# Attention with a top-k mask: key blocks ordered by halves of the queries, products by the block

### Which function is being tuned?

```python
x = L0_attn_x
h = layernorm(x)
q, k, v = (split_heads(h @ W + b) for W, b in ((Wq, bq), (Wk, bk), (Wv, bv)))
scores = einsum('bhnd,bhmd->bhnm', q, k) / sqrt(32)
threshold = top_k(scores, 512)[0][..., -1:]
scores = where(scores < threshold, -1e9, scores)
out = einsum('bhnm,bhmd->bhnd', softmax(scores), v)
x = x + merge_heads(out) @ Wo + bo
x = x + ffn(layernorm(x))      # a gated channel mix of x and x shifted by one row
```

### What does the change do?

The 16 blocks are made in another order: all eight key tiles for the first 512 queries, then all eight for the second 512 (before, both halves of a key tile one after the other). So the first eight blocks need only the first four drops. VectorE's program now has drops 0 to 3, evacuations 0 and 1, the reduction of the flag, drop 4, evacuation 2, drop 5, evacuation 3, the flag and `exact`, then drop 6, evacuation 4, drop 7, evacuation 5. Each evacuation also waits until the drop of its tile is done. The ring of exponentials has 8 buffers, not 4, and the product with the values is done and signalled for each block, not for two at a time. TensorE makes scores 2 and 3 after the first two blocks, and scores 4 to 7 after the first four products.

```diff
@@ -633,7 +633,7 @@
         aug_parts = sb("aug_parts", [P, HD], BF16)
         augT = [sb(f"augT{i}", [P, HD], BF16) for i in range(3)]
         identb = sb("identb", [P, P], BF16)
-        PRING = 4
+        PRING = 8
         PR = [sb(f"PR{i}", [P, HALF]) for i in range(PRING)]
         oT = two(sb, "oT", [P, HALF])
 
@@ -675,7 +675,6 @@
         LOADS = 8
         AUGS = 4
         BLK = NB * T
-        PAIRS = T
         CNT = 3 * T
         UNROLL = 6
         FIRST = 6
@@ -752,7 +751,7 @@
                     load_a(k + 2, par)
                 if do_c:
                     if steady or k - 3 >= 0:
-                        sp.wait_ge(pv_done, PAIRS * (k - 2))
+                        sp.wait_ge(pv_done, BLK * (k - 2))
                     load_d(k - 1, 1 - par)
                     sp.wait_ge(augT_done, k)
                     rows = qb2[1 - par][ROWS:ROWS + PARTS, :].rearrange("i (t q r) -> i t q r", q=GH, r=HD)
@@ -965,12 +964,12 @@
                 def exponent(j):
                     act.wait_ge(d_done, BLK * g + j + 1)
                     if steady or k > 2 or j >= PRING:
-                        act.wait_ge(pv_done, PAIRS * g + (j - PRING) // 2 + 1)
+                        act.wait_ge(pv_done, BLK * g + j - PRING + 1)
                     nc.scalar.activation(PR[j % PRING][:, :], ps_d[j % DB][:, :], ACT.Exp,
                                          scale=SCALE).then_inc(exp_done, 1)
 
                 def copy_product():
-                    act.wait_ge(pv_done, PAIRS * (g + 1))
+                    act.wait_ge(pv_done, BLK * (g + 1))
                     if steady or k >= 4:
                         act.wait_ge(at_stored[par], turn(k, par, -4, 16 * NB) + 16 * NB)
                     nc.scalar.copy(oT[par][:, :], ps_m[:, :]).then_inc(copied, 1)
@@ -1109,6 +1108,9 @@
 
                 def evacuate(t):
                     dve.wait_ge(s_done, T * (k + 1) + t + 1)
+                    if do_d:
+
+                        dve.wait_ge(m_ready, T * (k - 2) + t + 1)
                     if t == 0:
                         dve.wait_ge(a_loaded[old], turn(k, par, 1, 16 * (LOADS + 1)) + 16 * (LOADS + 1))
 
@@ -1134,19 +1136,22 @@
                     dve.sem_inc(passed_dve, 1)
                     nc.vector.transpose(augT[(z + 1) % 3][:, :], aug_parts[:, :]).then_inc(augT_done, 1)
 
+
                 if do_d:
                     dve.wait_ge(thr_ready, k - 1)
                     for t in range(4):
                         drop(t)
+                if do_a:
+                    evacuate(0)
+                    evacuate(1)
                 if do_c:
                     dve.wait_ge(miss_ready, k)
                     reduce_flag().then_inc(flag_ready, 1)
-                if do_d:
-                    for t in range(4, T):
+                for t in range(4, 6):
+                    if do_d:
                         drop(t)
-                if do_a:
-                    for t in range(2):
-                        evacuate(t)
+                    if do_a:
+                        evacuate(t - 2)
                 if do_c:
                     dve.wait_ge(flag_ready, k)
                     dve.sem_inc(passed_dve, 1)
@@ -1179,9 +1184,11 @@
                             dve.drain()
                         dve.drain()
                     dve.drain().then_inc(exact, 1)
-                if do_a:
-                    for t in range(2, 6):
-                        evacuate(t)
+                for t in range(6, T):
+                    if do_d:
+                        drop(t)
+                    if do_a:
+                        evacuate(t - 2)
 
                 if do_c:
                     turn_y(0)
@@ -1238,12 +1245,12 @@
 
                 def distance(j):
 
-                    t, nh = j // NB, j % NB
+                    t, nh = j % T, j // T
                     s = slice(nh * HALF, (nh + 1) * HALF)
                     if j == 0:
                         pe.wait_ge(d_loaded[par], turn(k, par, -2, 16 * (LOADS + 1)) + 16 * (LOADS + 1))
                         pe.wait_ge(rows_loaded[par], turn(k, par, -2, 16 * AUGS) + 16 * AUGS)
-                    if j < NB:
+                    if t == 0:
                         pe.wait_ge(m_ready, T * g + T // NB * (nh + 1))
                     if j >= DB:
                         pe.wait_ge(exp_done, BLK * g + j - DB + 1)
@@ -1259,31 +1266,28 @@
                                                 start=False, stop=(i == T // NB - 1))
                     last.then_inc(d_done, 1)
 
-                def products(t):
-
-                    pe.wait_ge(exp_done, BLK * g + NB * (t + 1))
-                    if t == 0 and (steady or k > 2):
+                def product(j):
+
+                    t, nh = j % T, j // T
+                    pe.wait_ge(exp_done, BLK * g + j + 1)
+                    if j == 0 and (steady or k > 2):
                         pe.wait_ge(copied, g)
-                    for h in range(NB):
-                        last = nc.tensor.matmul(ps_m[h * COLS:(h + 1) * COLS, :], v_in[par][:, t, :],
-                                                PR[(NB * t + h) % PRING][:, :], start=(t == 0), stop=(t == T - 1))
-                    last.then_inc(pv_done, 1)
+                    nc.tensor.matmul(ps_m[nh * COLS:(nh + 1) * COLS, :], v_in[par][:, t, :], PR[j % PRING][:, :],
+                                     start=(t == 0), stop=(t == T - 1)).then_inc(pv_done, 1)
 
                 if do_a:
                     scores(0)
                     scores(1)
-                if do_d:
-                    for j in range(DB):
+
+                for j in range(BLK + DB):
+                    if do_d and j < BLK:
                         distance(j)
-
-                for j in range(DB, BLK + DB):
-                    if do_a and j - DB < T - 2:
-                        scores(2 + j - DB)
-                    if do_d:
-                        if j < BLK:
-                            distance(j)
-                        if j >= DB + 1 and (j - DB) % NB == 1:
-                            products((j - DB) // NB)
+                    if do_d and j >= DB:
+                        product(j - DB)
+                    if do_a and j < DB - 1:
+                        scores(2 + j)
+                    if do_a and DB <= j < DB + 4:
+                        scores(4 + j - DB)
 
             run(pe, iteration)
 
```

### Where does the old version spend its time?

One profiled execution on the slowest core, in us unless ns is written; L12 is line 12 of the kernel. 1 busy time (PEld: TensorE's weight loads), 2 busy tenths in 40 slices (PEclk: granted clock), 3 DMA queues, 4 the chain that ended last, 5 costly groups with the idle time before them and its releaser, 6 DMA issues. The chain is left out here.

```text
span 6484.3 us, 106007 instructions
## 1 busy us (share of the span) xinstructions
PE 4868.0 (75%) x24652; PEld 2263.7 (35%) x24652; DVE 4920.3 (76%) x8051; ACT 5030.5 (78%) x8882; POOL 3425.4 (53%) x6900
## 2 busy tenths in 40 slices
PE   7875677777777787777777777677777777666888
PEld 4443222333332332323333333233333233224665
DVE  6664887888887877878878877788888788765665
ACT  3434987999988997989989989899989899862333
POOL 2222655666656665656656666566666566542221
PEclk9888888888888888888888888888988888888998
DMA  4342111111111111111111111111111111113332
GB/s 146 139 163 99 50 41 44 49 50 50 51 49 41 52 49 41 49 42 49 51 49 51 49 48 48 45 50 48 47 49 50 44 48 50 44 36 110 113 115 76
DMA packets 398215, 400.82 MB, mean 62 GB/s; under 512 B 206320, under 2 KB 273904, under 8 KB 397296
## 3 DMA queue, kind: packets, MB, share of 16 engines
q1 hardware_dynamic: 397296, 391.50, 19.3%
HBM read 288.36 MB, written 102.24 MB: 60 GB/s over the span
## 5 line engine op out<-in xcount | busy, mean ns | idle before, releaser
L946 ACT ACTIVATE sign_out<-Z,tneg 128x1024 bf16<-128x1024 f32 x3072 | 3511.0, 1145 | 261.0 <-DVE Z L1117 166.6
L1117 DVE TENSOR_SCALAR_CACHE_REDUCE Z<-ps_s,shift_in 128x1024 f32<-128x1024 f32 x1024 | 1298.2, 1280 | 606.4 <-PE ps_s L1235 535.4
L806 POOL TENSOR_SCALAR Y<-Z,y_scale,y_bias 128x1024 f32<-128x1024 f32 x1024 | 1385.7, 1360 | 224.9 <-issue 176.2
L969 ACT ACTIVATE PR<-ps_d 128x512 f32<-128x512 f32 x2048 | 1213.5, 593 | 333.1 <-PE ps_m L1268 189.1
L1252 PE MATMUL ps_d<-qa,ka 128*128 128x512 bf16 x2048 | 873.2, 426 | 755.5 <-DVE M L1107 622.5
L1268 PE MATMUL ps_m<-PR,v_in 128*64 128x512 f32 x4096 | 1150.0, 641 | 349.6 <-ACT PR L969 349.6
L1128 DVE MAX8 cand<-Y 128x8 f32<-128x1024 f32 x1024 | 1234.1, 1215 | 0.0
L1233 PE MATMUL ps_s<-ka,qa 128*128 128x512 bf16 x2048 | 886.1, 433 | 247.8 <-DVE Z L1117 163.7
L1123 DVE TENSOR_SCALAR Y<-Y 128x1024 int32<-128x1024 int32 x1024 | 786.9, 768 | 176.3 <-POOL Y L806 176.3
L1257 PEld LDWEIGHTS ps_d<-identb,M 128*128 128x128 bf16 x8192 | 708.8, 108 | 603.6 <-issue 210.2
L1257 PE MATMUL ps_d<-identb,M 128*128 128x128 bf16 x8192 | 886.3, 237 | 0.0
(11 more groups left out here) (173 smaller groups left out, 5380.0 us busy)
## 6 DMA issues: line engine op xcount, KB each, us to landing
qa<-q_parts SPq DMA_DIRECT2D x512, 128.0 KB
ka<-k_parts SPq DMA_DIRECT2D x256, 128.0 KB
ka<-k_parts SPq DMA_DIRECT2D x512, 64.0 KB
qb<-q_parts SPq DMA_DIRECT2D x256, 128.0 KB
kb<-k_parts SPq DMA_DIRECT2D x512, 64.0 KB
q_parts<-p_qp SPq DMA_DIRECT2D x16, 1536.0 KB, 5.2
k_parts<-p_kp SPq DMA_DIRECT2D x16, 1536.0 KB, 5.2
att<-oT SPq DMA_DIRECT2D x256, 66.0 KB
```

The costliest lines, as they stand in the source:

```text
L806: nc.gpsimd.tensor_scalar(Y[t % YRING][:, :], zo[:, t, :], y_scale[:, t:t + 1], y_bias[:, t:t + 1], ALU.mult, ALU.add).then_inc(y_ready, 1)
L946: nc.scalar.activation(sign_out[t % 2][:, :], source[:, t, :], ACT.Sign, bias=at[:, t:t + 1], scale=BELOW, accum_out=acc[r][:, t:t + 1]).t ...
L969: nc.scalar.activation(PR[j % PRING][:, :], ps_d[j % DB][:, :], ACT.Exp, scale=SCALE).then_inc(exp_done, 1)
L1117: nc.vector.tensor_scalar(zn[:, t, :], ps_s[t % 2][:, :], shift_in[old][:, t:t + 1], None, ALU.add, ALU.max, accum_out=top[:, t:t + 1]).th ...
```

### How long did it take before?

| | us |
|---|---|
| median of 3 runs (lowest, highest) | 6485.11 (6485.1, 6487.44) |
| the profiled execution's own time | 6486.04 |
| its span | 6484.3 |
| busy TensorE | 4868.0 (75%) |
| busy VectorE | 4920.3 (76%) |
| busy ScalarE | 5030.5 (78%) |
| busy GpSimd | 3425.4 (53%) |
| ScalarE idle just before the exponentials, L969 | 333.1 |
| TensorE idle just before `distance`, L1252 | 755.5 |

### What was expected?

It took a loop between VectorE and GpSimd to bound the attention stage. Its terms, 1.1 - 0.4 + 0.2 + 0.7 - 0.4 - 0.6 = +0.6 us a turn, made about 77 us over 128 turns: 6560 us, range 6430 to 6660.

### Did it help?

The kernel now needs 10.1% more time.

The changed kernel takes 7143.05 us (median of 4; 7134.18 to 7149.28), the kernel before 6486.27 us: a ratio of 1.1012, 95% interval [1.0996, 1.1029]. That is 657 us, or 5.13 us for each of the 128 turns of the attention stage. The profiled execution's span is 7147.5 us. Its mean granted TensorE clock was 0.915, above the 0.868 before, so the clock does not explain the loss.

What follows compares the result with a forecast made beforehand.

Steps and rivals of the forecast that it cites:

- The loop between VectorE and GpSimd sets the turn: Attention stage: drops, `exact`, GpSimd's eight passes, ranking and threshold bound each turn, not ScalarE, though ScalarE is busiest.
- ScalarE's idle time is off that loop: ScalarE before the exponentials: its idle time, 333.1 us in all, does not lie on the loop between VectorE and GpSimd.
- The deeper ring and the single products remove much of it: ScalarE before the exponentials: both edits remove much of its 333.1 us of idle time, with no gain on the loop.
- `exact` 1.1 us later, by two more evacuations and two fewer drops: VectorE ahead of `exact`: six drops and four evacuations, not eight and two, at 0.67 and 1.2 us each.
- 0.2 us more for evacuations 2 and 3: VectorE ahead of `exact`: evacuations 2 and 3 may wait for their scores, adding about 0.2 us a turn.
- The flag's wait hidden behind the evacuations: VectorE before the flag's reduction: the early evacuations hide its wait, winning 0.4 us a turn.
- Drops 6 and 7 hold up GpSimd's short steps by 0.7 us: GpSimd just after `exact`: two drops now run beside its short steps and may cost some 0.7 us a turn.
- Ranking keeps up and wins 1.0 us: GpSimd's passes: earlier evacuations end its 0.4 us wait for ranking and win 0.6 us of slowing beside VectorE, each turn.
- a gain of 0.3: GpSimd's side, per turn: short steps lose 0.7 us, the wait for ranking wins 0.4 and the passes win 0.6.

### Why was the prediction wrong?

It forecast slower, 6560 us in a range of 6430 to 6660; the time is 7143.05 us, 657 us above the kernel before where 77 were forecast. The direction was right, but most of the loss came by a step that the forecast did not have.

**The main cause.** Before GpSimd may begin its passes, VectorE's sequencer takes a decision: it loads a flag from SBUF in four register loads, branches over a recount that is seldom needed, and drains. From the first load to GpSimd's start that takes 5.3 us before and 5.5 after. In the kernel before, the decision began 5.28 us after GpSimd's threshold step (the one that ends the loop's round; all these intervals are medians over turns) and ran while VectorE worked through drops (masking a tile) and evacuations (moving a tile of scores to SBUF) that were queued ahead of it and waited for nothing. In the changed order it begins 9.11 us after the step: the flag is reduced behind two evacuations (1.8 us later), and the loads then stand behind evacuation 3's wait for its scores (2.0 us more): in 101 turns they began 0.14 to 0.32 us after TensorE's last matmul for it. So GpSimd started 4.0 us later in a turn that grew by 5.1. A wait that only put the decision behind the second evacuation, added to the kernel before, made it 530 us slower, to 7026.09 us; reducing the flag ahead of the evacuations and deciding ahead of evacuations 2 and 3, with the rest of the change kept, brought the changed kernel to 6629.5 us, 514 of its 657 us (3.4 us a turn in front of GpSimd's start, 0.7 behind it).

**The loop between VectorE and GpSimd sets the turn: right.** Drops, `exact`, GpSimd's passes, ranking and threshold still follow one another without slack: the intervals of the loop grew by 5.1 us in the median turn, and 657 us over 128 turns is 5.13.

**ScalarE's idle time is off that loop: right. The deeper ring and the single products remove much of it: wrong.** ScalarE now waits 4.7 us a turn for GpSimd, so it does not set the turn. Before the exponentials it was idle for 333.1 us in all, and is for 530.0 now: the wait for products (189.1 us) is gone, the wait for blocks grew from 141.2 to 517.0. The single products also made TensorE busy for 2184.0 us instead of 1150.0, since no two of them start together any more; with that kept, the kernel with the early decision took 6629.5 us, so it is not the main cause.

**`exact` 1.1 us later, by two more evacuations and two fewer drops: the step that failed.** The forecast priced `exact`, VectorE's signal that starts GpSimd, by the engine work ahead of it, with 0.2 us more for evacuations 2 and 3 that may wait for their scores. GpSimd's start came 4.0 us later (10.67 to 14.67 us after the step). The row that had it was GpSimd's wait, which names VectorE's queue (DVEq), a sequencer instruction, and not an engine instruction as its releaser. The forecast did not see the decision, a chain of 5.3 us that ran beside that work before; its drain came 0.7 us after the end of that work in a turn of the kernel before. The 0.2 us were priced as a wait of the evacuations alone: their own waits for TensorE are small (59.4 us in the whole run), but the decision stood behind one of those waits, and behind a later flag, and began 3.8 us later.

**The flag's wait hidden behind the evacuations: true, and worth nothing.** VectorE's wait for the flag's inputs, 0.4 us a turn before, is gone (0.9 us in 4000). But the two evacuations that hide it move the flag, and with it the decision, back.

**Drops 6 and 7 hold up GpSimd's short steps by 0.7 us: right, they took 0.8 us more; what it left out is the passes behind them.** The rows of `below`, GpSimd's first step after `exact`, from 1500 to 5500 us show the drop beside it. Before:

```profile
L832 POOL TENSOR_SCALAR below<-e x100: 235/235/238, 1505.3 to 5484.5; 128x8 f32<-128x8 f32 x100
```

In the changed kernel:

```profile
L831 POOL TENSOR_SCALAR below<-e x88: 448/748/754, 1528.5 to 5467.6; 128x8 f32<-128x8 f32 x88
```

In the changed kernel with the early decision, where evacuations 2 and 3 run beside it instead of drop 6:

```profile
L831 POOL TENSOR_SCALAR below<-e x97: 237/237/239, 1532.6 to 5490.4; 128x8 f32<-128x8 f32 x97
```

The steps up to the first pass took 3.26 us instead of 2.45, and the first four passes 7.87 us instead of 6.34. Drop 7 and the first flips of ranking now run beside these passes; that they are the cause, and which of them costs how much, was not tested. The Trainium skill (GPSIMD Engine Reference, 1. Specifications) says that GpSimd's SBUF interfaces are shared with VectorE and contended by some of its instructions; the trace agrees: 748 ns with a drop beside the step, against 237 with evacuations.

**Ranking keeps up and wins 1.0 us: the right sign, but outweighed.** The wait for ranking, up to 1.9 us long before, is at most 0.4 us now, which is the gap that the other passes show too. The stretch between the fourth pass and the fifth became 5.52 us for 5.72, the last four passes 8.34 for 8.78: 0.6 us won. But the forecast did not count what the first four passes lost (1.5 us; medians of parts do not add up exactly). Together GpSimd's side lost 1.25 us a turn (28.14 to 29.39) where the forecast's terms for it made a gain of 0.3.

**Open:** the last 134 us between the changed kernel with the early decision and the kernel before (6495.76 us on the same chip). Its trace shows GpSimd waiting for ScalarE (2.1 us a turn), first passes that remain slower (7.6 us for four, against 6.3), and TensorE busy with single products (2121.2 us, against 1150.0); none was tried alone. Open too is why the changed kernel with VectorE's old order took 6858.08 us: the decision is early there again behind the flag, but the flag itself is late (6.61 us after the step, against 4.72), as GpSimd waits for ScalarE's sign sums.

### What carries over to other kernels?

A decision on data (register loads, branch, drain) is a chain of its own on the engine's sequencer: find its rows, and count from its first load, not from the work around it. Let it begin as soon as its data is there, with work queued ahead of it that waits for nothing; an instruction that must wait for another engine, put in front of it, sends the whole chain onto the critical path. Two small products that run at the same time may take TensorE less than the same two apart: compare the busy time of the group, not the mean of one. A wait that names a queue, or "issue" before an instruction behind a branch, is where to look.

### What did the runs show of the hardware?

The four register loads from SBUF, with one register operation of 0.2 us behind them, took 2.04 us up to the branch (median; 309 to 522 ns each in the turn shown), which is more than the evacuation of a tile of 128 x 1024 (1.28 us). The Trainium skill (Runtime: NRT & Kernel Launch, Instruction fetch mechanics) gives about 200 ns for the load of a register, without saying so of words in SBUF; here the median load of the turn took 414 ns, twice that.

The branch record is 72 ns long, but the next instruction, behind the body that is jumped over, starts 2.9 us later in both kernels (medians 2.86 and 2.97). The Trainium skill (Runtime: NRT & Kernel Launch, Instruction fetch mechanics) says that a taken branch to a target outside the fetched window must first fetch it; that would fit, but no run here tells a fetch from another cost of the jump.
